# Semaphore clears, the ln_w load and the first loads of r, moved around the start of a chunk scan

**Trace summary.** The page is one execution under the profiler, slowest core; times in us unless marked ns, Lnnn a source line. Parts: engine busy times, 40 slices in busy tenths (PEclk is TensorE's granted clock), DMA queues, the critical chain, the costliest instruction groups (busy, mean ns, idle before and its releaser), DMA issues. The chain is left out here.

```text
span 772.1 us, 27097 instructions
## 1 busy us (share of the span) xinstructions
PE 553.0 (72%) x8784; PEld 374.4 (48%) x8785; DVE 488.5 (63%) x1971; ACT 271.6 (35%) x996; POOL 323.9 (42%) x489
## 2 busy tenths in 40 slices
PE   4996999999706971256666666603899799999930
PEld 3764555555304540246666666602766455555510
DVE  5552666666436358278888888888474466666626
ACT  1331333333203440346666666522242233333300
POOL 4165677776400014122222222255026677777520
PEclk9697999999957995555555555555889999999975
DMA  7995222232063111821111001120100222223107
GB/s 267 347 377 186 70 93 88 85 84 72 2 207 122 58 52 55 56 58 27 27 27 27 7 22 25 27 56 0 56 1 0 71 91 83 86 87 82 50 1 272
DMA packets 52554, 65.75 MB, mean 85 GB/s; under 512 B 24374, under 2 KB 45590, under 8 KB 51424
## 3 DMA queue, kind: packets, MB, share of 16 engines
q1 hardware_dynamic: 39216, 37.55, 16.6%
q0 software_dynamic: 9216, 21.00, 9.1%
q10 hardware_dynamic: 4080, 6.69, 2.5%
HBM read 48.42 MB, written 20.97 MB: 90 GB/s over the span
## 5 line engine op out<-in xcount | busy, mean ns | idle before, releaser
L1367 PE MATMUL bank<-work 32*32 32x16 f32 x6112 | 120.6, 227 | 71.0 <-ACT work L1290 46.3
L1367 PEld LDWEIGHTS bank<-work 32*32 32x32 f32 x6112 | 110.4, 152 | 81.2 <-issue 78.1
L775 PE MATMUL bank<-w_gu,work 128*64 x384 | 136.1, 498 | 2.3 <-ACT work L713 1.1
L775 PE MATMUL bank<-work 128*64 128x384 f32 x384 | 136.2, 498 | 0.0
L631 POOL DMA_INDIRECT res_d<-work,put x96 | 97.9, 1020 | 60.3 <-DVE work L660 45.6
L625 POOL DMA_INDIRECT work<-xln_d,take x96 | 98.2, 1023 | 34.2 <-issue 28.0
L801 PE MATMUL bank<-w_d,work 128*64 x384 | 92.7, 381 | 1.9 <-ACT work L727 1.8
L801 PE MATMUL bank<-work 128*64 128x256 f32 x384 | 92.7, 381 | 0.0
L675 DVE COPY work<-w_gu 128x768 f32 x96 | 57.9, 603 | 39.8 <-issue 27.3
L775 PEld LDWEIGHTS bank<-w_gu,work 128*64 128x64 f32 x384 | 48.9, 138 | 64.1 <-issue 63.2
L801 PEld LDWEIGHTS bank<-w_d,work 128*64 128x64 f32 x384 | 51.3, 137 | 42.2 <-issue 23.2
(11 more groups left out here) (216 smaller groups left out, 1082.2 us busy)
## 6 DMA issues: line engine op xcount, KB each, us to landing
w_gu<-w_gu_in SPq DMA_DIRECT2D x3, 3456.0 KB, 24.9
work<-res_d SPq DMA_DIRECT2D x16, 512.0 KB, 6.6
w_d<-w_d_in SPq DMA_DIRECT2D x3, 1152.0 KB, 28.6
xln_d<-work SPq DMA_DIRECT2D x16, 128.0 KB, 1.8
w_gu<-w_gu_in ACTq DMA_DIRECT2D x1, 1920.0 KB, 11.8
w_d<-w_d_in SPq DMA_DIRECT2D x3, 576.0 KB, 30.8
work<-xln_d,take POOLq DMA_INDIRECT x96, 3.1
res_d<-work,put POOLq DMA_INDIRECT x96, 2.4
```

What stands on the lines that cost most here:

```text
L775: mm = pe.matmul(ps_gu[v][q, 0:2 * I], xt[:, v, f * P + q.start:f * P + q.stop], w, start=(f == 0), stop=(f == DH - 1), tile_position=(0, ...
L1367: mm = pe.matmul(out[q, f], lhs[q, f], rhs[q, f], start=start and f == 0, stop=stop and f == 1, skip_group_check=True, tile_position=(b, b))
```

**Starting point.**

| | before |
|---|---|
| time, median of 3 runs | 775.27 us (772.13 to 1350.68) |
| profiled execution, its own time | 773.86 us |
| span of its records | 772.1 us |
| VectorE busy in the span | 488.5 us (63%) |
| TensorE busy in the span | 553.0 us (72%) |
| granted TensorE clock, 292 to 335 us | 0.50 of full speed |

**Task.**

```python
k = (x @ Wk).reshape(B, T, H, Dh); k = k * rsqrt(sum(k * k, -1, keepdims=True) + EPS)
v = (x @ Wv).reshape(B, T, H, Dh)
beta = sigmoid(x @ Wbeta) * 2.0
...
def step(S, inp):                       # one chunk; S is the state, carried from chunk to chunk
    qi, ki, vi, ei = inp
    kh = einsum('bchd,bhde->bche', ki, S)
    target = vi - ki
    mu = mean(kh, -1, keepdims=True)
    rstd = rsqrt(var(kh, -1, keepdims=True) + EPS)
    kh_hat = (kh - mu) * rstd
    g = w * kh_hat + b - target          # w is ln_w, b is ln_b
    gw = g * w
    v_new = (gw - mean(gw, -1, keepdims=True) - kh_hat * mean(gw * kh_hat, -1, keepdims=True)) * rstd
    A = einsum('bchd,bshd->bhcs', qi, ki)
    A = where(tri, A, 0.0) * transpose(ei, (0, 2, 1))[:, :, None, :]
    qh = einsum('bchd,bhde->bche', qi, S) - einsum('bhcs,bshe->bche', A, v_new)
    o = qi + _ln(qh, w, b)
    S = S - einsum('bchd,bche->bhde', ki * ei[..., None], v_new)
    return (S, o)
```

**Patch.** SyncE clears the semaphores inside the scan's block, after it has issued the loads of r, and the block for the clears is gone. ln_w is loaded in the last block of `attention_inputs`, into 32 columns at the end of the work buffer. ScalarE issues the eight loads of tile 0 of r at the end of that same block, as soon as the store of tile 0 has landed. SyncE no longer waits for the stores in that block; it does so first in the scan's block.

```diff
-        clear(nc, [sems[name] for name in sems if name.startswith("ffn_") or name in ATT_AGAIN])
-        scan(nc, S, d, x1_d)
+        scan(nc, S, d, x1_d, [sems[name] for name in sems if name.startswith("ffn_") or name in ATT_AGAIN])
...
-def clear(nc, semaphores):
-
-    with nc.Block() as block:
-        @block.sync
-        def _(sp):
-            for s in semaphores:
-                sp.sem_clear(s)
...
+def a_room(S):
+
+    return S["work"][:, 9872:9904].rearrange("p (f e) -> p f e", f=2)
+
+
+def r_rows(S):
+    return S["r_d"].rearrange("(i c) (h n) -> h c i n", c=C, n=2 * DK)
...
             sp.dma_start(b_row, d["ln_b_row"].broadcast_to([P, D])).then_inc(row_in, 16)
+            for f in range(2):
+
+                sp.dma_start(a_room(S)[:, f, :], d["ln_w"][f * HH:(f + 1) * HH, :].unsqueeze(1)
+                             .broadcast_to([HH, C, DK])).then_inc(S["sem"]("scan_a_in"), 16)
             rows = S["r_d"].rearrange("(j p) n -> j p n", p=P)
             for j in range(NT):
                 sp.wait_ge(r_ready, j + 1)
                 sp.dma_start(rows[j], paired[j % 4]).then_inc(r_out[j % 4], 16)
-            for u in range(4):
-                sp.wait_ge(r_out[u], 16 * NT // 4)
...
+            act.wait_ge(r_out[0], 16)
+            for h in range(HH):
+                act.dma_start(V["r"][h * C:(h + 1) * C, 0:CT, :], r_rows(S)[h][:, 0:CT, :]
+                              ).then_inc(S["sem"]("scan_r_first"), 16)
...
-        ("state", (2 * DK,)), ("a", (2, DK)), ("one_a", (2, 4 * DK)), ("parts", (2, 8 * DK)),
+        ("state", (2 * DK,)), ("one_a", (2, 4 * DK)), ("parts", (2, 8 * DK)),
...
+    V["a"] = a_room(S)
...
-            src = S["r_d"].rearrange("(i c) (h n) -> h c i n", c=C, n=PAIR)
-            w = d["ln_w"]
-            for f in range(2):
-
-                sp.dma_start(V["a"][:, f, :], w[f * HH:(f + 1) * HH, :].unsqueeze(1).broadcast_to([HH, C, DK])
-                             ).then_inc(a_in, 16)
-
-            for part, loaded in ((slice(0, CT), r_first), (slice(CT, NC), r_rest)):
-                for h in range(HH):
-                    sp.dma_start(r[h * C:(h + 1) * C, part, :], src[h][:, part, :]).then_inc(loaded, 16)
+            for u in range(4):
+                sp.wait_ge(S["sem"](f"att_r_out{u}"), 16 * NT // 4)
+            for h in range(HH):
+                sp.dma_start(r[h * C:(h + 1) * C, CT:NC, :], r_rows(S)[h][:, CT:NC, :]).then_inc(r_rest, 16)
+            for used_up in used:
+                sp.sem_clear(used_up)
             sp.dma_start(V["gate"], by_tile(S["gate_d"])).then_inc(loaded_back, 16)
```

More of the change, by code:

```diff
@@ L1161, in outputs, with scan @@
     return r[h * C:(h + 1) * C, j * CT:(j + 1) * CT, :]
-def scan(nc, S, d, x1_d):
+def scan(nc, S, d, x1_d, used):
     B = 2 * C
```

**Forecast.** The prediction took the hand-over from forming r to the chunk scan as the bound, ended by the long loads' landing. Landing near 322 instead of 331.1 gains 9 us, perhaps 10; 775.3 - 9.3 gives about 766 us, range 762 to 771.

**Outcome.** The edit saved 1.1% of the run time.

| | before | after |
|---|---|---|
| time, median | 775.38 us (4 runs) | 764.61 us (4 runs, 762.72 to 767.52) |
| profiled execution, span | 772.1 us | 762.9 us |
| ratio after to before | | 0.989, 95% interval 0.9843 to 0.9937 |
| VectorE busy in the span | 488.5 us | 488.5 us |

The ratio and its interval are of the fast runs alone, without the one of 1350.68 us before, so the ratio is not the quotient of the two medians. By the ratio the kernel is 1.1% faster; it is about 10.8 us by the medians and 9.2 us by the two spans. The work of VectorE is the same to the tenth of a microsecond, so the gain is idle time.

What follows compares the result with a forecast made beforehand.

Steps and rivals of the forecast that it cites:

- 9 to 10 us forecast: At the hand-over to the chunk scan: long loads of r land near 322, not 331.10, gaining 9 us, perhaps 10.
- the earlier first chunk: At the scan's start: VectorE's first chunk comes 9 us sooner, not added because it runs beside the long loads' gain.
- up to 1 us more to the clears: Behind the long loads in the scan: clears push the gate load off their tail, making the gain perhaps 10 us, not 9.
- the sum of 9.3 us: Whole kernel: the gain taken off 775.3 us, everything behind the hand-over merely shifting, giving about 766 us.
- the start of the scan near 309.5: Hand-over: scan starts near 309.5 us, an estimate, instead of 312.73, with the long loads first in SyncE's queue.
- 322 was forecast: Before VectorE's third chunk: the long loads land 12 to 13 us after the scan's start, near 322 instead of 331.10.
- The danger named for the other side: End of the old stage: ScalarE's eight issues take 1.24 us each, hold it to about 315; landing 331 again, 775 us.

**Why the prediction was right, and where one term was not borne out.**

**The main cause.** The kernel is 1.1% faster by the ratio (medians 775.38 and 764.61 us) because the eight long loads of r, the 56 chunks behind the first tile, are issued 8.59 us sooner after r is stored: 7.61 us behind the first store of r where it was 16.20. VectorE's third chunk waits for their landing before and after, 5.62 and 5.48 us, and comes 9.84 us sooner; at the last chunk the difference is 10.01. The prediction said that this, and not the earlier first chunk, is the sum, and that is what came: 9 to 10 us forecast, 9.8 in the traces, 766 us forecast, 764.61 measured. That the landing of those loads holds the third chunk was shown by taking VectorE's wait for them out of the changed kernel: the third chunk then started 5.1 us sooner.

**The parts.** Each was put back by itself, and the start of the long loads moved by 3.98 us for the block of clears with its barrier, by 2.96 for the short loads in the same queue, by 1.51 for the ln_w loads: 8.45 in all, of 8.59 measured. VectorE's third chunk moved by 5.21, 3.36 and 0.94 us, 9.51 of 9.84. The kernel took 771.16 us with the clears put back alone and 770.09 with the short loads alone; the intervals of these ratios to before (0.9944 and 0.9929) overlap that of the change (0.989), so the parts rest on one trace each and not on the times. The 58 clears filled 3.7 us of SyncE's queue while every engine stood; within the scan they take 3.3 us while the first chunks run.

**The first chunk is off the path, as far as the third chunk goes.** It starts 10 us sooner, but by the prediction its gain was not to be added, and it isn't: with ln_w loaded late the first chunk came 3.93 us later, the third only 0.94, and VectorE's wait ahead of the third fell from 5.48 to 2.17 us. Yet the last chunk came 1.96 us later there, since the fifth chunk waited for TensorE. So a late first chunk is not wholly free, which the prediction did not say.

**The step that was not borne out.** The prediction gave up to 1 us more to the clears, which were to hold the gate load off the tail of the long loads. From their first issue to the third chunk those loads did take 11.86 us where it was 13.11. But with the gate load issued directly behind them, ahead of the clears, they took 10.37 us. So the term's size came true and its reason is not shown; that the sum of 9.3 us came within 0.6 us of the 9.84 measured is in part luck. Over the six kernels that wait for these loads the stretch lies between 10.37 and 13.11 us, and its cause is open; the time of the eight issues goes roughly with it, 5.74 us in the shortest case and 6.86 in one of 13.09.

**The start, by two errors that cancel.** The prediction put the start of the scan near 309.5, and the long loads with it. Counted from the first store of r as in the kernel before, the scan started at 308.30 and the first long load went out at 309.40 (308.94 and 310.04 in the trace of the kernel after). So the scan began 1.2 us sooner than was said, and the long loads did not go out with it: SyncE first waited for the last store of r, issued at 307.0 and landed about 2.6 us later. Counted in the same way the third chunk came at 321.26, where 322 was forecast.

**ScalarE's issues.** The danger named for the other side was that ScalarE's eight issues of 1.24 us hold the end of the old stage to about 315; eight of them from 303.7 come to 313.6. They took 4.37 us from 304.13, none over 0.89 us, and ended at 308.50. That is little, but not nothing: with the short loads issued by SyncE in the scan's block again, the scan began 5.41 us behind the first store where it was 6.51, the stores of r landed in 1.9 us at most where it was 2.6, and SyncE's first load went out 0.73 us sooner. So moving the eight short loads brought 2.96 us and not their full 3.65.

**What the prediction did not see.** Behind the wait for r stands a second limit of nearly the same length. With VectorE's wait taken out of the changed kernel, its third chunk started 5.1 us sooner, and at the last chunk nothing of that was left (190.95 us behind the first store for 190.75). TensorE has two gaps there, of 2.04 and 2.32 us, and packets of an instruction queue pass among the data in the same microseconds. With the gate load moved behind the first tile as well, the second gap fell to 0.67 us, and the last chunk came 1.96 us sooner than in the changed kernel. In the kernel before, the first gap was 3.34 us and ended at 329.58, 1.5 us ahead of the third chunk:

```profile
329.58 1.05 PE L1367 MATMUL bank<-work 32*32 32x64 f32 x48 [3.34 <-issue]
```

The change moved this limit too: the gap ended 27.79 us behind the first store before and 17.81 after. Whether taking the wait alone out of the kernel before would have brought anything was not tried. The Trainium skill, in "Runtime: NRT & Kernel Launch", section "Instruction fetch mechanics", says that a sequencer fetches blocks of 16 KiB over a DMA queue of its own and that crossing a block is mostly hidden. The traces agree with the queue and the size (one packet of 0.02 MB). If the gaps are such crossings, the traces differ on the hiding: the second gap was 0.67 us with the DMA engines idle and 2.32 us with the gate load in them (1.23 us with ln_w loaded late), and the first, beside the long loads, 0.29 to 3.34 us over the eight kernels. That the gaps are TensorE's own instruction loads is argued and not shown, as no row names the engine of a packet. Two things speak for it: in the two kernels without the wait both gaps stand at the same place of the program, 123 matmuls apart (95 and 28), and in all eight kernels the first gap ended 1.4 to 1.9 us after a packet of the instruction queue q8 did.

**What to carry to other kernels.**

At a hand-over between stages, look for the wait that ends last a few steps into the new stage, not for the first one: then what stands in the issuing queue ahead of that transfer costs about its issue time. Here 58 clears with their barrier cost 3.98 us, eight short loads 2.96 and two loads of ln_w 1.51. What only makes the first step sooner brings little: of 3.93 us at the first chunk 0.94 reached the third and 1.96 the last. Before taking such a wait away, look at the other engines' idle time in the same stretch. Here TensorE's first gap ended 1.5 us ahead of the end of the wait in the kernel before, and removing the wait alone from the changed kernel gave nothing.

**What the runs showed of the hardware.**

- A clear of a semaphore takes 25 to 49 ns by its record, but 58 of them take 3.3 to 3.7 us of the queue, 57 to 64 ns each (3.3 and 3.7 us over 58).
- Eight loads of 112 KB in runs of 128 B (32 values of a chunk and a head) keep the DMA engines full: in two of the changed kernel's microseconds the engines moved 1448 packets and 0.21 MB, about 100 GB/s, where the gate load with packets of 1 KB moved 302. The Trainium skill, "DMA: Bandwidth & Descriptors", section "Why small descriptors are slow (HBM only)", names a fixed cost of each packet; these rows agree with its direction, 103 GB/s at 128 B for 302 at 1 KB. The view is that of the DMA queues, 316 to 318 us and 322 to 324 us.

```profile
DMA packets 1448, 0.21 MB, mean 103 GB/s; under 512 B 1446, under 2 KB 1446, under 8 KB 1446
```

```profile
DMA packets 575, 0.60 MB, mean 302 GB/s; under 512 B 0, under 2 KB 574, under 8 KB 574
```

- The issue of such a load grew from 0.34 us for the first to 1.19 us for the last of the eight, while the earlier ones were in flight and the DMA engines full. The first seven short loads, issued with the engines mostly idle, took 0.43 to 0.45 us each in the kernel before.
- The stores of r, issued while ScalarE issued the short loads, took up to 2.6 or 2.7 us to land in six kernels, and 1.9 us at most in the two without those loads.
